# Two expert layers: norm chunks unrolled with doubled buffers, logits kept in PSUM, spread in four pieces, weights' low halves inside the search rounds

### What is the reference?

```python
x = x + _L1_ffn_ref(_layernorm(x, axis=-1), L1_ffn_Wg, L1_ffn_W1, L1_ffn_W2)   # layers 5 and 7

logits = xt @ Wg                              # 2048 x 8
probs = jax.nn.softmax(logits, axis=-1)
_, top_idx = jax.lax.top_k(probs.T, cap)      # cap = 256 tokens for each expert
sel = jnp.zeros((E, T), dtype=bool).at[jnp.arange(E)[:, None], top_idx].set(True)
masked = jnp.where(sel, pT, -jnp.inf)
tok2exp = jnp.where(sel.any(axis=0), jnp.argmax(masked, axis=0), jnp.argmax(pT, axis=0))
weights = jnp.take_along_axis(probs, tok2exp[:, None], axis=1)[:, 0]
for e in range(E):
    gate = jnp.where(tok2exp == e, weights, 0.0)
    out = out + gate[:, None] * (jax.nn.gelu(xt @ W1[e], approximate=False) @ W2[e])
```

### Which lines change?

Three things differ in both expert layers. The chunk loop is unrolled on all three engines; `xn`, `xnT` and the transposes' PSUM bank get a second buffer each, and the logits of all chunks stay in one PSUM bank, which the softmax reads directly. The spread product is made in four pieces, each with its own signal to TensorE. The low halves of the two weight arrays are made in eight pieces of 512 columns, one in each search round, between the count's signal to TensorE and the wait for its answer.

```diff
@@ -263,7 +263,9 @@
         m_w2 = big_words(16, E, FB, D)
         hid = W4K[:, 0:4, :].rearrange("p (a f) t -> p a f t", a=2)
         xacc = xn
-        logit = big_words(24, NT, E)
+        moe_xn = xn[:, :, :], W4K[:, 6, :].rearrange("p (t d) -> p t d", d=D)
+        moe_xnT = xnT[:, :], W4K[:, 5, :]
+        logit = ps[1][:, 0:NT * E].rearrange("p (t e) -> p t e", e=E)
         spread = big_words(64, NT, CANDS, E)
         prob = spread[:, :, 0, :]
         ra = big_words(25.0, NT, E)
@@ -423,7 +425,6 @@
         hhi_ready = sem("hhi_ready")
         hlo_ready = sem("hlo_ready")
         logit_psum = sem("logit_psum")
-        logit_ready = sem("logit_ready")
         lexp_in = sem("lexp_in")
         lexp_ready = sem("lexp_ready")
         tie_in = sem("tie_in")
@@ -975,19 +976,29 @@
             project_attention(2 * NC, c_wo[:, :], tile_of)
 
             def experts(s, n):
-                front(s, 0)
-                with pe.Fori(0, NC) as c:
+                def moe_front(c):
+                    pe.wait_ge(xn_ready, NFR * s + c + 1)
+                    if c >= 2:
+                        pe.wait_ge(xT_ready, NFR * s + c - 1)
+                    for t in range(TPC):
+                        mm = pe.transpose(ps[7 * (c % 2)][:, t * P:(t + 1) * P], moe_xn[c % 2][:, t, :], ident[:, :])
+                    mm.then_inc(xT_psum, 1)
+
+                moe_front(0)
+                moe_front(1)
+                for c in range(NC):
                     transposed(s, c)
-
-                    pe.wait_ge(logit_ready, c + (NC * n + 1))
                     for t in range(TPC):
-                        mm = pe.matmul(ps[1][:, t * E:(t + 1) * E], xnT[:, t * P:(t + 1) * P], m_wg[:, :], start=True, stop=True)
+                        mm = pe.matmul(logit[:, c * TPC + t, :], moe_xnT[c % 2][:, t * P:(t + 1) * P], m_wg[:, :], start=True, stop=True)
                     mm.then_inc(logit_psum, 1)
-                    front(s, c + 1)
+                    if c + 2 < NC:
+                        moe_front(c + 2)
+                pe.sem_inc(xT_psum, 1)
 
                 rounds = (ROUNDS + 1) * n
-                pe.wait_ge(prob_ready, n + 1)
                 for t in range(NT):
+                    if t % TPC == 0:
+                        pe.wait_ge(prob_ready, NC * n + t // TPC + 1)
                     mm = pe.transpose(ps[2 + t // TPC][:, (t % TPC) * P:(t % TPC + 1) * P],
                                       spread[:, t, :, :].rearrange("p k e -> p (k e)"), ident[:, :])
                 mm.then_inc(probT_psum, 1)
@@ -1004,7 +1015,7 @@
                 flat = "p t e -> p (t e)"
                 pe.matmul(ps[6][:, 0:NT * E], below[:, :], tie.rearrange(flat), start=True, stop=False)
                 pe.matmul(ps[6][:, 0:NT * E], ones[:, :], ra.rearrange(flat), start=False, stop=True).then_inc(rank_psum, 1)
-                pe.wait_ge(w16_ready, 2 * (n + 1))
+                pe.wait_ge(w16_ready, ROUNDS * (n + 1))
                 pe.wait_ge(xall_ready, NC * (n + 1) + 1)
                 PAIRS = ((0, 0), (0, 1), (1, 0))
 
@@ -1331,13 +1342,15 @@
 
             def experts(s, n):
                 stats(s)
-                front(s, 0)
-                with act.Fori(0, NC) as c:
-                    act.wait_ge(xT_ready, c + (NFR * s + 1))
-                    act.activation(x16[:, 0, bass.ds(c * CT, CT)], xnT[:, :], ACT.Copy, scale=S_MLP).then_inc(xhi_ready, 1)
-
-                    act.wait_ge(xall_ready, c + (NC * n + 2))
-                    front(s, c + 1)
+                for c in range(NC):
+                    act.wait_ge(xT_psum, NFR * s + c + 1)
+                    if c >= 2:
+                        act.wait_ge(xall_ready, NC * n + c)
+                        act.wait_ge(logit_psum, NC * n + c - 1)
+                    act.activation(moe_xnT[c % 2], ps[7 * (c % 2)], ACT.Copy).then_inc(xT_ready, 1)
+                    act.wait_ge(xT_ready, NFR * s + c + 1)
+                    act.activation(x16[:, 0, c * CT:(c + 1) * CT], moe_xnT[c % 2], ACT.Copy, scale=S_MLP).then_inc(xhi_ready, 1)
+                act.sem_inc(xT_ready, 1)
                 act.wait_ge(lexp_in, n + 1)
                 act.activation(rb, ra, ACT.Exp).then_inc(lexp_ready, 1)
                 act.wait_ge(wm_in, WM_IN + 32 * (n + 1))
@@ -1767,7 +1780,7 @@
             proto_layer(3, 1)
 
 
-            for credit, n in ((amask_ready, 1), (logit_ready, 1), (ye_taken, 2), (hlo_ready, 2), (xall_ready, 1), (r_taken, 2)):
+            for credit, n in ((amask_ready, 1), (ye_taken, 2), (hlo_ready, 2), (xall_ready, 1), (r_taken, 2)):
                 dve.sem_inc(credit, n)
 
             stats(4)
@@ -1841,28 +1854,38 @@
 
             def experts(s, n):
                 stats(s, gathered=True)
-                front(s, 0)
-                with dve.Fori(0, NC) as c:
-                    front(s, c + 1)
-
-                    dve.wait_ge(xhi_ready, c + (NC * n + 1))
-                    here = bass.ds(c * CT, CT)
-                    dve.scalar_tensor_tensor(x16[:, 1, here], xnT[:, :], S_MLP, x16[:, 0, here],
+                def moe_front(c):
+                    dve.wait_ge(xT_psum, NFR * s + max(c - 1, 0))
+                    for t in range(TPC):
+                        ins = dve.tensor_scalar(moe_xn[c % 2][:, t, :], X[:, c * TPC + t, :], mean[:, c * TPC + t:c * TPC + t + 1],
+                                                rstd[:, c * TPC + t:c * TPC + t + 1], ALU.subtract, ALU.mult)
+                    ins.then_inc(xn_ready, 1)
+
+                def moe_low(c):
+                    dve.wait_ge(xhi_ready, NC * n + c + 1)
+                    here = slice(c * CT, (c + 1) * CT)
+                    dve.scalar_tensor_tensor(x16[:, 1, here], moe_xnT[c % 2], S_MLP, x16[:, 0, here],
                                              ALU.mult, ALU.subtract).then_inc(xall_ready, 1)
-                    dve.wait_ge(logit_psum, c + (NC * n + 1))
-                    dve.tensor_scalar(logit[:, bass.ds(c * TPC, TPC), :], ps[1][:, 0:TPC * E].rearrange("p (t e) -> p t e", e=E),
-                                      1.0, None, ALU.mult).then_inc(logit_ready, 1)
-                front_left(s)
-                dve.wait_ge(logit_ready, NC * (n + 1) + 1)
+
+                moe_front(0)
+                moe_front(1)
+                for c in range(NC):
+                    if c + 2 < NC:
+                        moe_front(c + 2)
+                    moe_low(c)
+                dve.sem_inc(xn_ready, 1)
+                dve.wait_ge(logit_psum, NC * (n + 1))
 
                 steps.done(dve.tensor_reduce(r16[:, :], logit, AX, ALU.max))
                 dve.tensor_tensor(ra, logit, col(r16[:, :], E), ALU.subtract).then_inc(lexp_in, 1)
                 dve.wait_ge(lexp_ready, n + 1)
                 steps.done(dve.tensor_reduce(r16[:, :], rb, AX, ALU.add))
                 steps.done(dve.reciprocal(r16[:, :], r16[:, :]))
-                dve.tensor_tensor(spread, rb.unsqueeze(2).broadcast_to([P, NT, CANDS, E]), col(col(r16[:, :], CANDS), E),
-                                  ALU.mult).then_inc(prob_ready, 1)
-                dve.wait_ge(prob_ready, n + 1)
+                for c in range(NC):
+                    here = slice(c * TPC, (c + 1) * TPC)
+                    dve.tensor_tensor(spread[:, here, :, :], rb[:, here, :].unsqueeze(2).broadcast_to([P, TPC, CANDS, E]),
+                                      col(col(r16[:, here], CANDS), E), ALU.mult).then_inc(prob_ready, 1)
+                dve.wait_ge(prob_ready, NC * (n + 1))
                 steps.mark(dve.memset(thr[:, :], 0))
                 steps.mark(dve.tensor_copy(cand[:, 0:1], steps_at[:, 0:1]))
                 steps.wait()
@@ -1875,18 +1898,22 @@
                                       ALU.is_ge, ALU.mult).then_inc(count_in, 1)
                     if r < ROUNDS - 1:
                         steps.mark(dve.tensor_tensor(cand[:, 1:2], thr[:, :], steps_at[:, r + 1:r + 2], ALU.bitwise_or))
+                    if r < ROUNDS // 2:
+                        es = slice(2 * r, 2 * r + 2)
+                        dve.wait_ge(w16_high, 2 * n + 1)
+                        dve.scalar_tensor_tensor(w1_16[:, 1, es, :], m_w1[:, es, :], S_MLP, w1_16[:, 0, es, :],
+                                                 ALU.mult, ALU.subtract).then_inc(w16_ready, 1)
+                    else:
+                        bs = slice(4 * r - 2 * ROUNDS, 4 * r - 2 * ROUNDS + 4)
+                        dve.wait_ge(w16_high, 2 * n + 2)
+                        dve.scalar_tensor_tensor(w2_16[:, 1, bs, :], m_w2.rearrange("p e b o -> p (e b) o")[:, bs, :], S_MLP,
+                                                 w2_16[:, 0, bs, :], ALU.mult, ALU.subtract).then_inc(w16_ready, 1)
                     dve.wait_ge(count_psum, rounds + r + 1)
                     steps.done(dve.tensor_copy(digit[:, :], ps[1][:, 0:1]))
                     if r < ROUNDS - 1:
```

(6 more changed lines are left out.)

### What does the profiler show before the change?

One profiled execution on the slowest core, in us unless ns is written; L12 is line 12 of the kernel. 1 busy time (PEld: TensorE's weight loads), 2 busy tenths in 40 slices (PEclk: granted clock), 3 DMA queues, 4 the chain that ended last, 5 costly groups with the idle time before them and its releaser, 6 DMA issues. The chain is left out here.

```text
span 2129.9 us, 32708 instructions
## 1 busy us (share of the span) xinstructions
PE 1749.3 (82%) x12810; PEld 742.1 (35%) x12810; DVE 1301.2 (61%) x2304; ACT 1373.9 (65%) x1842; POOL 67.5 (3%) x146
## 2 busy tenths in 40 slices
PE   5858588888888885695597769999999999997388
PEld 4536321111111254564365512222222222222356
DVE  5585700000000174575887888999899999972687
ACT  1113499999999842313374817777777777776266
POOL 2000000000000000010001500000000000000000
PEclk9979889999999987797698979999999999999589
DMA  1000000000000000001000000000000000000000
GB/s 52 1 15 0 0 1 1 1 1 1 1 1 1 1 5 1 1 2 40 1 0 6 2 0 1 1 1 1 1 1 1 1 1 1 1 1 13 28 1 20
DMA packets 10527, 11.13 MB, mean 5 GB/s; under 512 B 1985, under 2 KB 8481, under 8 KB 10401
## 3 DMA queue, kind: packets, MB, share of 16 engines
q1 hardware_dynamic: 10400, 9.36, 1.5%
HBM read 8.25 MB, written 1.05 MB: 4 GB/s over the span
## 5 line engine op out<-in xcount | busy, mean ns | idle before, releaser
L1399 ACT ACTIVATE probs<-banks 128x512 f32<-128x512 f32 x1024 | 529.6, 603 | 186.4 <-PE banks L1140 185.1
L2046 DVE TENSOR_REDUCE W4K<-banks 128x2 f32<-128x1024 f32 x472 | 556.2, 1221 | 65.0 <-PE banks L1150 65.0
L1283 ACT ACTIVATE BIG<-banks 128x1536 f32<-128x1536 f32 x342 | 459.2, 1584 | 1.4 <-PE banks L704 1.2
L1140 PE MATMUL banks<-BIG 128*128 128x512 f16 x1024 | 308.7, 385 | 3.9 <-DVE W4K L2068 2.8
L716 PE MATMUL banks<-BIG 128*32 128x512 f32 x2048 | 274.5, 608 | 6.0 <-DVE W4K L1713 5.6
L1162 PE MATMUL banks<-probs,W4K 128*32 128x512 f32 x2048 | 273.6, 606 | 0.8 <-ACT probs L1399 0.6
L704 PE MATMUL banks<-BIG 32*128 32x512 f16 x1024 | 134.3, 386 | 61.7 <-ACT BIG L1283 61.7
L1140 PEld LDWEIGHTS banks<-BIG 128*128 128x128 f16 x1024 | 81.4, 97 | 290.2 <-ACT probs L1399 248.5
L1713 DVE COPY W4K<-banks 128x512 f32<-128x512 f32 x16 | 11.1, 692 | 268.0 <-PE banks L716 268.0
L1150 PE MATMUL banks<-BIG 64*128 64x512 f16 x944 | 146.8, 385 | 0.6
L1352 ACT ACTIVATE W4K<-banks 128x1024 f32<-128x1024 f32 x64 | 65.4, 1022 | 100.2 <-PE banks L1016 93.3
(11 more groups left out here) (338 smaller groups left out, 1997.9 us busy)
## 6 DMA issues: line engine op xcount, KB each, us to landing
BIG<-in_m_w SPq DMA_DIRECT2D x2, 1024.0 KB, 5.4
BIG<-W4K SPq DMA_DIRECT2D x64, 1.0 KB
out<-X SPq DMA_DIRECT2D x1, 1024.0 KB, 5.1
a_proj<-in_a_proj SPq DMA_DIRECT2D x16, 1.0 KB
BIG<-in_f_B SPq DMA_DIRECT2D x1, 256.0 KB, 2.8
BIG<-in_f_A SPq DMA_DIRECT2D x1, 256.0 KB, 3.0
a_proj<-in_r_wr SPq DMA_DIRECT2D x1, 256.0 KB, 2.7
W4K<-in_r_br SPq DMA_DIRECT2D x1, 256.0 KB, 3.1
```

Source lines behind the costliest of these rows:

```text
L1140: pe.matmul(ps[score_bank(m)], RK[:, head, kt * P:(kt + 1) * P], RQ[:, head, i % NC * CT:(i % NC + 1) * CT], start=True, stop=True).then_i ...
L1283: act.activation(cprobs[:, m % CRING:m % CRING + w, :], banks[:, m % (2 * CW):m % (2 * CW) + w, :], ACT.Exp, scale=1.0 / (S_COS * S_COS * ...
L1399: act.activation(probs[:, kt % 2, j, :], ps[score_bank(m)], ACT.Exp, scale=1.0 / (S_ROT * S_ROT * (DH + RD) ** 0.5)).then_inc(rexp_done, 1)
L2046: dve.tensor_reduce(mxp[:, b % 2, col0:col0 + TPC * NC + 1:TPC * NC], banks[:, bank:bank + 2, :], AX, ALU.max).then_inc(ring_taken, 1)
```

### How long did it take before?

| what | before |
| --- | --- |
| median of 3 runs | 2127.66 us |
| the profiled execution: its time, its span | 2131.87 us, 2129.9 us |
| PE / DVE / ACT busy, share of the span | 82% / 61% / 65% |
| layer 5: first normalization starts, first expert matmul starts | 975.92 us, 1040.25 us |
| layer 7: first normalization starts, gates done | 1967.20 us, 2036.73 us |
| low half of a 512-wide chunk (L1850) | 0.69 us |
| low halves of each weight array, 2048 wide (L1885, L1888) | 2.28 us each |

### What did the forecast say?

No engine is full; a VectorE-TensorE-ScalarE chain bounds the serial stretch before each expert layer's passes. Per layer 3.9 + 1.6 + 3.7 - 0.5 = 8.7 us, twice 17.4: 2127.7 - 17.4 = 2110 us, range 2105 to 2116.

### What happened to the run time?

Change in run time: -1.1%.

The changed kernel takes 2105.70 us (median of 4 runs, 2105.28 to 2106.56), the kernel before 2128.03 us (4 runs, 2124.85 to 2131.67). The ratio is 0.9886, with a 95% interval of 0.9872 to 0.9900. The profiled execution took 2106.56 us and its span is 2104.8 us, against 2131.87 and 2129.9 us before.

A forecast was written before the change was run, and what follows sets the result against it.

The forecast's parts named there:

- norm and router term: First transposes to softmax's first reduction: with two buffers TensorE alone limits, about 11.5 us; 3.9 us saved per layer, evictions included.
- the low halves' pieces: Search rounds: each 512-wide piece takes about 0.69 us, lengthening a round by 0.06 us; 0.5 us charged for eight.
- nothing would be given back later: Expert passes after the serial stretch: they should start sooner and run as before, so 17.4 us comes off 2127.7.
- Spread: Spread product and its transposes: a quarter is ready after some 0.65 us, not the whole 2.29; 1.6 us saved per layer.
- Low halves: Threshold's reading after the search: taking out the two 2.28 us conversions ahead of it gives back 3.7 us per layer.
- The feared other side: Search rounds and chunk loop: pieces add 5.5 us, unrolled chunks stall beyond the spread's gain; about 2132 us; slower 0.02.

### Why the prediction had the direction right and the size too small

The main cause of the gain: the serial stretch ahead of the expert passes became 11.5 us shorter in layer 5 and 11.75 us shorter in layer 7, 23.2 us of a span of 2129.9, because waits between engines, and work that the next step did not need, left its chain. The largest part is the second buffers: with one buffer alone put back the norm and router stage took 15.40 us in place of 11.50, and the kernel's ratio to the one before rose from 0.9886 to 0.9924. Right behind it come the low halves: put back behind the search, they made the stretch from the search's first count to the threshold's reading 3.6 to 3.7 us longer in each layer.

The forecast was 2110 us (2105 to 2116), 17.4 us less than before, from 8.7 us per layer. Measured are 2105.7 us: 22.3 us less by the medians, 24.3 us by the ratio (21.3 to 27.2). The median lies at the lower edge of the range, and the forecast's 2127.7 us less 24.3 is 2103.4, below it. By the traces 2.8 and 3.05 us per layer were missing from the forecast's sum. Its norm and router term was 1.27 us too small, it put the softmax at nothing without a reason, where 1.26 us came, and it charged 0.5 us for the low halves' pieces, of which at most 0.1 us appeared. That nothing would be given back later held: the expert passes kept their 91 and 93 us.

**Norm and router: the mechanism right, the term mis-sized.** The forecast said that with second buffers TensorE alone would limit this stage, and took its load as four times 1.12 us of transposes and 1.87 us of logits, 12.0 us, about 11.5 after the overlap of tails; 3.9 us would be saved. TensorE did become the limit: it was busy for 10.29 of the 10.30 us. But the load is 10.28 us, from the first transposes at 977.01 to the logits' end at 987.29, and the stage gave 5.17 us. The 1.12 and 1.87 us run from a group's start to the end of its last matmul, and that last end overlaps the next group; the distance between starts is what adds up. With two buffers a step is 2.46 us and not 2.99.

The trace of the kernel before showed only a part of this. There the next transposes started 1.72 us after the logits (978.98 to 980.70), and with that distance the sum is 4 x 1.12 + 3 x 1.72 + 1.87 = 11.5 us, no less than the forecast's figure. The other 1.2 us came to light only when the groups no longer waited for ScalarE: the logits then started 0.88 us after the transposes (980.54 to 981.42), and the next transposes 1.57 us after the logits (981.42 to 982.99). One thing that differs in the rows is the load of the logits' weights: it began 0.21 us ahead of their first matmul (981.21), while the transposes still ran, and in the kernel before 0.01 us ahead (978.97). Whether that is the whole reason was not tried.

By the runs, 0.81 of the 5.17 us is the fifth chunk (taken out of the kernel before alone: 15.86 us), 0.46 the rest of the unrolling and the eviction of the logits, which were not told apart (one buffer, unrolled: 15.40), and 3.90 the second buffers. That these alone equal the forecast's 3.9 is luck: the forecast meant the whole stage, evictions included.

**Softmax: a term left out.** The forecast gave this stretch no gain. It gave 1.26 us in each layer, the load of Exp's table. In the old loop's last turn, which prepared a fifth chunk of zeros behind the four, ScalarE copied that empty chunk at 992.59 and loaded the table behind it, so that Exp started at 994.50, 1.30 us after the subtraction that it needs had ended; in the changed kernel this is 0.03 us. That copy is the cause: put back into the changed kernel, it took the stretch from 1.60 to 2.92 us; taken out of the kernel before with the rest of its loop's extra chunk, it brought 2.86 down to 1.60. The forecast followed the wait of the first reduction, on the empty chunk's transposes, and not ScalarE's program, where the same chunk stood in front of the load.

On this the Trainium skill ("ScalarE: Activation LUTs", section "What ACT_TABLE_LOAD costs") gives about 1283 ns for the load and about 1380 ns for a drain, about 2.66 us in all. The trace agrees on the load (1.28 us) and not on the sum: in the kernel before Exp started 1.31 us after the copy ended (993.19 to 994.50), and with the copy put back, 1.31 us again (989.43 to 990.74).

**Spread: as forecast.** For making the product in four pieces, so that TensorE starts on the first, 1.6 us per layer were forecast; 1.40 and 1.59 us came. The 1.40 is layer 5, where the old kernel's 16 transposes ran partly at the higher clock (3.49 us, against 3.68 us in the changed one). With the product in one piece again the stretch to the first count was 1.19 and 1.59 us longer.

**Low halves: the mechanism right, a cost counted that is not there.** The 3.7 us that the two late products held back the threshold's reading came back whole, and 0.5 us were charged for the pieces stretching the rounds, 0.06 us each. A piece takes 0.68 us and fits between the count's signal and TensorE's answer: it starts 0.07 us after the start of the small instruction ahead of it, which takes 0.15 us (999.66 and 999.73), and ends as the answer comes, so rounds take 3.75 us with and without it. So 3.65 and 3.75 us came, not 3.2.

This was so at the lower clock, where TensorE's answer takes 0.59 us. In layer 5 the first round ran at the upper clock, the answer took 0.38 us, and there the piece did cost something: the round took 3.63 us, against 3.54 us with the low halves put back behind the search.

The feared other side, a slower kernel from pieces that land wholly on the rounds and unrolled chunks that stall, did not show in any of the traces.

Not settled: the medians and the ratio differ from the 23.2 us by about one microsecond either way. That lies within the scatter of stretches that all these kernels share (828.06 to 831.66 us between the two expert layers and 974.23 to 978.52 us ahead of the first); what makes these vary was not tried.

### What carries over to other kernels?

Size a stage that one engine will limit by the distances between the starts of its groups, not by adding their durations, which hold tails that overlap; and read them where the groups follow each other without a wait. From a trace with waits the sum is an upper bound: here 12.0 us by durations and 11.5 with the one distance that could be read, against 10.28 measured. When a loop prepares one item ahead, look at what its last, empty turn keeps each engine from doing: here it cost 2.1 us per layer, more of it on ScalarE, which no wait pointed at, than on the chain that one would follow. Work that nothing needs yet fits free of charge into an engine's wait for an answer if a piece is no longer than that wait, here 0.68 us in about 0.7; when the answer came 0.2 us earlier, at the upper clock, the same piece cost 0.09 us.

### What did the hardware show that was not expected?

TensorE's granted clock, in the view of windows: the four lines are the changed kernel's norm and router stage, its softmax, the transposes of `spread` and the first count, in layer 5. The columns are the window, its length, the busy time and count of PE, PEld, DVE, ACT and POOL, the granted clock, the DMA share and GB/s.

```profile
977.00:987.30 10.30, 10.29 (x48) 9.82 (x48) 5.79 (x16) 6.08 (x9) 0.00 (x0) 0.50 0.66 203
987.30:989.70 2.40, 0.02 (x1) 0.02 (x1) 1.89 (x6) 1.72 (x2) 0.00 (x0) 0.50 0.00 0
989.70:993.40 3.70, 3.66 (x16) 3.25 (x16) 1.88 (x5) 3.48 (x3) 0.00 (x0) 0.50 0.00 0
993.40:996.20 2.80, 0.04 (x1) 0.04 (x1) 2.67 (x5) 0.00 (x0) 0.00 (x0) 0.89 0.00 0
```

TensorE was busy for 10.29 of 10.30 us at a granted clock of 0.50, the lower level of 1.2 GHz, to the end of the stage. The clock rose to the upper level only after the 16 transposes, and stayed there while TensorE had almost nothing to do: 0.89 on average over 2.80 us with 0.04 us busy; from 1000.4 to 1023.0 it was at 0.50 again. In layer 7 the same work left it at 0.50, in the first count too (1971.5 to 1974.2). What decides between the two was not tried. The small differences of the spread stretch go with it: in layer 5 the transposes took 3.68 us at 0.50 in the changed kernel, and 3.49 us at 0.55 in the kernel before.
